# Merged dense stage: the far product in two groups of 32 rows of TensorE, x of eight of 16 nodes added on TensorE through the identity

## The chip, the cores and the metric

The kernel runs on one core of a Trainium2 chip. The metric is the device time of one execution in microseconds (us). Before the change the median of three runs is 2134.66 us (2127.3 to 2135.53). A core has five engines, each with its own queue of instructions: TensorE (PE; its weight loads are shown apart as PEld), VectorE (DVE), ScalarE (ACT), GpSimd (POOL) and SyncE (SP), which here issues the DMAs. They meet only through semaphores. TensorE writes to PSUM; everything else lies in SBUF or in HBM.

## The reference

The network works on 100,000 nodes of 64 features and 25,000 edges (src, dst). It has two parts, each with a layer norm, a ReLU and a residual sum:

```python
edge_index = jnp.stack([src, dst])
h = jnp.maximum(_layernorm(x), 0.0)
x = x + hypergraph(h, edge_index)     # two hypergraph convolutions, W1 b1, W2 b2
h = jnp.maximum(_layernorm(x), 0.0)
x = x + gcn(edge_index, h)            # three GCN layers with batch norm

# hypergraph convolution: 3125 hyperedges
xt = x @ W
e = B_inv[:, None] * segment_sum(xt[node_idx], edge_idx, num_segments=3125)
out = D_inv[:, None] * segment_sum(e[edge_idx], node_idx, num_segments=100000) + b

# GCN layer
h = x @ W
agg = segment_sum(h[src] * (dinv[src] * dinv[dst])[:, None], dst, num_segments=N)
x = _bn(relu(agg + (dinv * dinv)[:, None] * h + b), gamma, beta)
```

`edge_idx` is `dst`, which runs up to 100,000 while there are 3125 hyperedges. An index beyond the last hyperedge reads the last row of `e`. So for most members of a node the second convolution adds the same row, `e2_last`. A node's share of that row is (number of its members beyond the last hyperedge) / (number of its members); the kernel calls this the node's far share.

## The kernel before

The program runs stages one after another, each closed by a barrier over all engines: tables are loaded (`load_tables`), nodes counted (`count_nodes`), the two hypergraph convolutions run over the few edges with a real hyperedge, then comes the merged dense stage (`dense_start`), three passes of messages for the GCN layers, and a last stage that writes the rows. The change touches the dense stage and two places that prepare for it.

**What the dense stage does.** The nodes lie in 49 chunks of 2048 (128 partitions, 16 nodes on each, so 1024 floats in a row). For each chunk it finishes `x` of the first part, stores it in a table of rows, makes the layer norm with ReLU for the nodes without an edge (`lone`), turns the chunk by TensorE and multiplies it by the first GCN weights. Beside it GpSimd gathers rows out of the stored table for the 198 tiles of 128 slots that later stages work on.

**One chunk on each engine, in program order** (the orders are written by hand as loops over `i`; line numbers are those of the profile):

- SP: `load(i+2)` brings `x` into one of three buffers `x_in`; `store(i-1)` writes the finished rows; `told(i-3)` counts a chunk as stored for GpSimd; `store_z(i-6)` writes the dense product.
- TensorE: every fourth chunk the far shares of four chunks are transposed into `shares` (L1463). Then `turn(i-3)`, eight transposes of 128 columns (L1482); `far(i+1)`, two matmul calls that multiply a chunk's 17 rows of shares (16 nodes and a row of ones for the bias) by `to_rows`, 512 columns each, into the two banks of the one buffer `far_ps` (L1472); `product(i-4)`, two calls with the GCN weights (L1492). The trace shows each such call as two matmul records, so `far` and `product` have four a chunk each.
- VectorE, `centre(i)`: the add of `x_in` and `far_ps` into `rows`, 1024 columns (L1358); the sum over each node's features (L1361); the deviation from the mean, a SCALAR_TENSOR_TENSOR (L1364). Then `lone(i-2)`: reciprocal, a product, and a second SCALAR_TENSOR_TENSOR (L1374 to L1376). Then `variance(i-1)`, the sum of the squares (L1369).
- ScalarE: two small columns of the row table (L1397); every fourth chunk the copy of `shares` out of PSUM (L1406); the root of a variance (L1410); ReLU of the dense product with its moments (L1426, L1433); two copies of the transposed chunk out of PSUM (L1418); the square of the deviation (L1440).
- GpSimd: 33 steps of six gathers (L1304); a step waits until the chunks that its rows come from are stored.

The order around the change is set by three semaphores. `far_ready` tells that `far_ps` is full: the add waits for it. `x_ready` tells that the add is done: `far` of the next chunk, the reduction, the store and the load into the same `x_in` wait for it. `cols_ready` tells that ScalarE's columns are written: the store waits for it.

In `load_tables` GpSimd fills column 16 of `far_share` with ones (L239). In `count_nodes` VectorE writes the shares into the other 16 columns (L518), within a row of steps that each wait for the one before (`step` is a `Chain`).

Of the kernel before, what the change touches and what calls it, by code (L numbers as in the profile page):

```python
# [23 lines left out]
XW = F + 2  # L24
SKIP_ROW = 30000
# [40 lines left out]
class Net:  # L66


    def __init__(self, nc, ctx, args):
# [51 lines left out]
        self.far_share = sb("far_share", [P, NC, G + 1])  # L121
# [31 lines left out]
def load_tables(net):  # L153

    nc, a = net.nc, net.args
    with ExitStack() as ctx:
# [24 lines left out]
        with nc.Block() as block:  # L181
# [49 lines left out]
            def _(pool):  # L231
# [7 lines left out]
                nc.gpsimd.memset(net.far_share[:, :, G:G + 1], 1.0).then_inc(consts_ready, 1)  # L239
# [82 lines left out]
def count_nodes(net, tables):  # L322
# [3 lines left out]
    with ExitStack() as ctx:  # L326
# [84 lines left out]
        with nc.Block() as block:  # L411
# [53 lines left out]
            def _(dve):  # L465
# [51 lines left out]
                step(nc.vector.reciprocal(inverse, members[:, :]))  # L517
                nc.vector.tensor_tensor(net.far_share[:, :, 0:G], far.rearrange("p (c g) -> p c g", g=G),  # L518
# [730 lines left out]
def dense_start(net, marks, slots):  # L1249
# [6 lines left out]
    SHARES = 4  # L1256
    with ExitStack() as ctx:
# [15 lines left out]
        shares = [sb(f"shares{k}", [G + 1, SHARES * P]) for k in range(2)]  # L1273
        to_rows, b2_row = sb("to_rows", [G + 1, G, F]), sb("b2_row", [G + 1, F])
# [5 lines left out]
        constants = 3  # L1280
# [6 lines left out]
        def over_nodes(t):  # L1287
            return t.rearrange("p (o f) -> p o f", o=1).broadcast_to([t.shape[0], G, F])

        def flat(t):  # L1290
            return t[:, :, :].rearrange("p g f -> p (g f)")

        with nc.Block() as block:
# [15 lines left out]
            @block.sync  # L1309
            def _(sp):  # L1310
                def load(c):
                    if c >= XB:
                        sp.wait_ge(m.x_ready.sem, m.x_ready.at(c - XB + 1))
                    sp.dma_start(flat(x_in[c % XB]), chunk_of(x1, c)).then_inc(m.z_in[c % XB].sem, 16)

                def store(c):
                    sp.wait_ge(m.x_ready.sem, m.x_ready.at(c + 1))
                    sp.wait_ge(m.cols_ready.sem, m.cols_ready.at(c + 1))
                    sp.dma_start(chunk_of(table, c), flat(rows[c % EB])).then_inc(m.z_out[c % EB].sem, 16)

                def told(c):
                    sp.wait_ge(m.z_out[c % EB].sem, m.z_out[c % EB].at(16 * (c // EB + 1)))
                    sp.sem_inc(m.chunks_out.sem, 1)

                def store_z(c):
                    sp.wait_ge(m.z_ready.sem, m.z_ready.at(2 * c + 2))
                    sp.dma_start(net.z[c, :, :], z[c % ZB][:, :]).then_inc(m.queue_rows[c % ZB].sem, 16)

                for c in range(2):
                    load(c)  # L1330
                for i in range(NC + 7):
                    if i + 2 < NC:
                        load(i + 2)
                    if 1 <= i <= NC:
                        store(i - 1)
                    if 3 <= i < NC + 3:
                        told(i - 3)
                    if 6 <= i < NC + 6:
                        store_z(i - 6)
                for k in range(ZB):  # L1340
                    sp.wait_ge(m.queue_rows[k].sem, m.queue_rows[k].at(16 * len(range(k, NC, ZB))))

            @block.vector
            def _(dve):
                step = Chain(dve, m.dve_step.sem, m.dve_step.at(0))
                part = slice(0, G + 1)
                step(nc.vector.tensor_tensor(to_rows[:, :, :], over_nodes(net.e2_last[part, :]), over(net.ident[part, 0:G]), ALU.mult))
                step(nc.vector.tensor_scalar(b2_row[:, :], net.conv_b[1][part, :], net.ident[part, G:G + 1], None, ALU.mult))
                step(nc.vector.tensor_tensor(to_rows[:, :, :], to_rows[:, :, :], over_nodes(b2_row[:, :]), ALU.add))
                assert step.n == constants  # L1350

                def centre(c):
# [38 lines left out]
            def _(act):  # L1391
                def columns(c):
# [3 lines left out]
                    for n, values in enumerate((net.dinv, net.table_row)):  # L1396
                        last = nc.scalar.activation(rows[k][:, :, F + n:F + n + 1], values[:, c * G:(c + 1) * G].rearrange("p (g o) -> p g o", o=1),  # L1397
                                                    ACT.Copy)
                    last.then_inc(m.cols_ready.sem, 1)

                def take_shares(q):
# [4 lines left out]
                    nc.scalar.activation(shares[q % 2][:, 0:width], shares_ps[0:G + 1, 0:width], ACT.Copy).then_inc(m.shares_ready.sem, 1)  # L1406
# [51 lines left out]
            def _(pe):  # L1458
                def turn_shares(q):
                    if q:  # L1460
                        pe.wait_ge(m.shares_ready.sem, m.shares_ready.at(q))
                    for c in range(SHARES * q, min(SHARES * (q + 1), NC)):
                        last = nc.tensor.transpose(shares_ps[0:G + 1, c % SHARES * P:(c % SHARES + 1) * P], net.far_share[:, c, :], net.ident[:, :])  # L1463
# [779 lines left out]
```

## Time and profile before

| what | value |
|---|---|
| median of three runs | 2134.66 us |
| the profiled execution | 2119.84 us |
| its span, first to last instruction | 2118.1 us |
| granted TensorE clock, mean over the span | 0.805 |
| busy over the span: PE, DVE, ACT, POOL | 68%, 58%, 43%, 54% |
| the dense stage, first add to last add of VectorE | 487.64 to 792.93 us |

Busy shares are of the whole span, in which stages with different limits follow one another; what the change meets is the dense stage alone. The granted clock is a share of full speed: 1.00 is TensorE at 2.4 GHz, 0.50 at 1.2 GHz, and a mean between them is time spent at either. In a timeline a row gives start, duration, engine, line, operation and tiles, the number of merged instructions (x4), and in brackets how long the engine was idle before it and who ended the wait. `slot_s` stands there for `rows`, `x_in` and the deviations too, which are views of that one buffer.

### The profile page before, as it was taken

How to read it: one execution, taken by the hardware profiler on the slowest of the kernel's cores; microseconds unless marked ns; L12 is line 12 of the kernel's file. 1: busy time of each engine (PE TensorE's matmuls, PEld its weight loads, DVE VectorE, ACT ScalarE, POOL GpSimd, SP SyncE). 2: the span in 40 equal slices, each digit the busy share in tenths (PEclk: the TensorE clock that was granted, in tenths of full speed). 3: DMA queues.
4: the chain of work that ended last, by engine and by line, in shares of the span. 5: the costliest groups of instructions: out<-in, count | busy, mean ns of one | idle time of the engine just before them, and what ended most of it. 6: DMA issues, size and time to landing. Idle time of an engine off the chain costs nothing. (4 is left out here: it accounts for less than half of the span.)

```text
span 2118.1 us, 27602 instructions
## 1 busy us (share of the span) xinstructions
PE 1434.7 (68%) x7560; PEld 1000.0 (47%) x7560; DVE 1226.7 (58%) x2797; ACT 915.8 (43%) x2323; POOL 1141.0 (54%) x1100
## 2 busy tenths in 40 slices
PE   1887201027888882788888899999799999333331
PEld 0444101023444441676767677777577777222220
DVE  5877633327999993676677344444455554554441
ACT  1999000003888884344444244444334443222220
POOL 4000033533788786777730477771077775277675
PEclk9999655555888886899899899999899999555555
DMA  6993112116888874433320377777456665799993
GB/s 160 331 408 145 23 19 22 19 19 188 268 262 267 271 249 149 104 49 47 47 36 21 98 191 186 185 189 182 142 176 218 209 206 167 271 330 336 328 322 119
DMA packets 191785, 368.37 MB, mean 174 GB/s; under 512 B 101854, under 2 KB 116069, under 8 KB 188071
## 3 DMA queue, kind: packets, MB, share of 16 engines
q1 hardware_dynamic: 134708, 333.40, 48.1%
q0 software_dynamic: 36768, 23.08, 7.3%
q10 hardware_dynamic: 20179, 10.35, 1.8%
q8 instruction: 57, 0.93, 0.2%
q14 instruction: 73, 0.60, 0.1%
HBM read 191.61 MB, written 212.40 MB: 191 GB/s over the span
## 5 line engine op out<-in xcount | busy, mean ns | idle before, releaser
L1805 POOL DMA_INDIRECT slot_s<-slot_rows,slot_from_i x392 | 396.2, 1011 | 304.1 <-POOLq L1792 185.2
L1304 POOL DMA_INDIRECT slot_g<-node_floats,slot_node_i x198 | 250.7, 1266 | 97.4 <-issue 64.0
L1956 PE MATMUL p_sums<-p_hot,slot_s 128*66 128x256 f32 x784 | 248.5, 400 | 65.9 <-DVE p_hot L1848 63.8
L2181 POOL DMA_INDIRECT out<-slot_g,slot_node_i x198 | 197.7, 998 | 125.1 <-SPq L2098 66.3
L1957 PE MATMUL p_sums<-ident,slot_g 128*66 128x128 f32 x1176 | 232.7, 281 | 0.0
L1801 POOL DMA_INDIRECT slot_s<-node_floats,slot_src_i x196 | 191.9, 979 | 68.7 <-issue 59.4
L1860 DVE TENSOR_TENSOR slot_g<-p_r,slot_share 128x128 f32<-128x128 f32 x297 | 86.6, 292 | 230.3 <-ACT p_r L1913 230.2
L2135 PE MATMUL fr_ps<-ident,slot_s 128*128 128x128 f32 x392 | 96.2, 428 | 173.4 <-ACT slot_s L2123 173.4
L1905 ACT ACTIVATE p_turn<-p_sums 66x512 f32<-66x512 f32 x196 | 116.4, 594 | 203.4 <-PE p_sums L1957 203.4
L1957 PEld LDWEIGHTS p_sums<-ident,slot_g 128*66 128x66 f32 x1176 | 162.7, 143 | 67.5 <-issue 10.9
L1967 PEld LDWEIGHTS p_prod<-slot_slot_w,p_turn 66*128 66x128 f32 x1188 | 171.5, 200 | 48.4 <-issue 45.9
L1985 PE MATMUL p_m_ps<-p_z,slot_dense_w 128*128 128x512 f32 x392 | 186.3, 598 | 0.0
L1913 ACT ACTIVATE p_r<-p_prod 128x128 f32<-128x128 f32 x297 | 81.9, 276 | 212.8 <-PE p_prod L1970 127.7
L1967 PE MATMUL p_prod<-slot_slot_w,p_turn 66*128 66x64 f32 x1188 | 172.6, 269 | 1.4 <-ACT p_turn L1907 1.4
L2135 PEld LDWEIGHTS fr_ps<-ident,slot_s 128*128 128x128 f32 x392 | 77.0, 223 | 192.5 <-ACT slot_s L2123 192.5
L2123 ACT ACTIVATE slot_s<-slot_s,slot_offset,slot_factor 128x512 f32<-128x512 f32 x98 | 74.4, 807 | 196.1 <-DMA slot_s<-node_floats 194.3
L1976 PE MATMUL slot_gram<-slot_g,p_r 128*128 128x130 f32 x594 | 134.5, 309 | 4.9 <-DVE slot_g L1860 4.8
L1956 PEld LDWEIGHTS p_sums<-p_hot,slot_s 128*66 128x66 f32 x784 | 99.5, 144 | 74.5 <-DVE p_hot L1848 58.1
L1472 PE MATMUL ds_far_ps<-ds_to_rows,ds_shares 17*128 17x512 f32 x196 | 113.1, 702 | 31.7 <-DVE slot_s L1358 29.8
L672 POOL DMA_INDIRECT h_got<-x_rows,h_src_i x7 | 7.3, 1036 | 236.2 <-issue 235.9
L2151 DVE TENSOR_TENSOR slot_s<-fr_ps,slot_s 128x512 f32<-128x512 f32 x98 | 67.6, 691 | 107.0 <-PE fr_ps L2135 104.0
L1492 PE MATMUL ds_m_ps<-ds_turned,gcn_w 128*128 128x512 f32 x196 | 123.9, 766 | 3.0 <-ACT ds_z L1426 2.9
(436 smaller groups left out, 3136.6 us busy)
## 6 DMA issues: line engine op xcount, KB each, us to landing
p_z<-z_units SPq DMA_DIRECT2D x98, 512.0 KB, 4.6
z_units<-p_z SPq DMA_DIRECT2D x98, 512.0 KB, 3.1
node_floats<-zero SPq DMA_DIRECT2D x21, 1232.0 KB, 31.9
node_floats<-slot_s SPq DMA_DIRECT2D x49, 528.0 KB, 4.9
slot_s<-node_floats SPq DMA_DIRECT2D x49, 528.0 KB, 6.8
slot_s<-x_rows SPq DMA_DIRECT2D x49, 512.0 KB
z_units<-ds_z SPq DMA_DIRECT2D x49, 512.0 KB
slot_s<-z_units SPq DMA_DIRECT2D x49, 512.0 KB, 5.3
```

Of the source, the lines that this page charges most:

```text
L1304: pool.indirect_dma_start(out=slots.g[:, n, :], out_offset=None, in_=net.rows[:, :], in_offset=bass.IndirectOffsetOnAxis(ap=slots.node_i[: ...
L1492: nc.tensor.matmul(m_ps[h][:, :], net.gcn_w[0][:, :], turned[c % 2][:, h * 512:(h + 1) * 512], start=True, stop=True).then_inc(m.unit_done ...
L1801: pool.indirect_dma_start(out=slots.s[:, t, :], out_offset=None, in_=net.rows[:, :], in_offset=bass.IndirectOffsetOnAxis(ap=slots.src_i[:, ...
L1805: pool.indirect_dma_start(out=slots.s[:, t, 0:GW], out_offset=None, in_=table[:, :], in_offset=bass.IndirectOffsetOnAxis(ap=slots.from_i[: ...
L1905: nc.scalar.activation(turn[p % TURNS][:, :, :, :], sum_view(p), ACT.Copy).then_inc(m.turn_ready.sem, 1)
L1956: nc.tensor.matmul(view[:, j, :, :], slots.s[:, 2 * p + j, :], hot[p % HOTS][:, j, :, :], start=True, stop=False)
L1957: last = nc.tensor.matmul(view[:, j, 0, :], slots.g[:, 2 * p + j, :], net.ident[:, :], start=False, stop=True)
L1967: last = nc.tensor.matmul(prod[p % 2][:, j * F:(j + 1) * F], turn[p % TURNS][:, j, 0, :], slots.slot_w[:, 0, :], start=True, stop=True)
L1976: nc.tensor.matmul(slots.gram[:, 0:2 * GW], r[p % GRAMS][:, :, :].rearrange("p t f -> p (t f)"), slots.g[:, 2 * p:2 * p + 2, 0:GW], start= ...
L1985: nc.tensor.matmul(m_ps[h][:, :], slots.dense_w[:, :], z[k][:, h * 512:(h + 1) * 512], start=True, stop=True).then_inc(m.unit_done.sem, 1)
L2135: t = nc.tensor.transpose(ps[2 * (c % 2) + h][:, j % 4 * P:(j % 4 + 1) * P], normed[c % 2][:, j * P:(j + 1) * P], net.ident[:, :])
L2181: pool.indirect_dma_start(out=out[:, :], out_offset=bass.IndirectOffsetOnAxis(ap=slots.node_i[:, n:n + 1], axis=0), in_=slots.g[:, n, 0:F] ...
```

## The change

`far_share` gets 64 columns a chunk instead of 17: the 16 shares and ones at columns 0 to 31, and the same again at 32 to 63. Transposed, the shares of a chunk stand on 17 partitions from 0 and on 17 partitions from 32. `to_rows` holds on the first group what the first eight nodes need, on the second group what the last eight need, 512 columns each. So the two calls of `far` read different groups of 32 rows of TensorE. A third call then adds `x` of the last eight nodes: the identity times 512 columns of `x_in`, on top of the second bank.

VectorE adds `x` and `far_ps` for the first eight nodes only. ScalarE copies the second bank into `rows` behind its two columns, and `cols_ready` now tells of that copy. New waits: `far` waits for the copy of the chunk before and for its `x`; the reduction waits for the copy; the load into an `x_in` buffer waits for `far`, which reads it too.

Core of the diff (the calls `quad(h)` give 17 partitions from 32h):

```diff
-        self.far_share = sb("far_share", [P, NC, G + 1])
+        self.far_share = sb("far_share", [P, NC, 2 * QUAD])
...
-                nc.gpsimd.memset(net.far_share[:, :, G:G + 1], 1.0).then_inc(consts_ready, 1)
+                nc.gpsimd.memset(net.far_share[:, :, :], 1.0).then_inc(consts_ready, 1)
...
+                step(nc.vector.tensor_tensor(net.far_share[:, :, QUAD:QUAD + G], far.rearrange("p (c g) -> p c g", g=G),
+                                             inverse.rearrange("p (c g) -> p c g", g=G), ALU.mult))
...
                 def load(c):
                     if c >= XB:
                         sp.wait_ge(m.x_ready.sem, m.x_ready.at(c - XB + 1))
+                        sp.wait_ge(m.far_ready.sem, m.far_ready.at(c - XB + 1))
...
-                    nc.vector.tensor_tensor(rows[k][:, :, 0:F], x_in[c % XB][:, :, :], far_ps[:, :].rearrange("p (g f) -> p g f", g=G),
+                    half = slice(0, G // 2)
+                    nc.vector.tensor_tensor(rows[k][:, half, 0:F], x_in[c % XB][:, half, :], far_ps[:, 0:512].rearrange("p (g f) -> p g f", g=G // 2),
                                             ALU.add).then_inc(m.x_ready.sem, 1)
                     dve.wait_ge(m.x_ready.sem, m.x_ready.at(c + 1))
+                    dve.wait_ge(m.cols_ready.sem, m.cols_ready.at(c + 1))
...
-                    last.then_inc(m.cols_ready.sem, 1)
+                    act.wait_ge(m.far_ready.sem, m.far_ready.at(c + 1))
+                    nc.scalar.activation(rows[k][:, G // 2:G, 0:F], far_ps[:, 512:1024].rearrange("p (g f) -> p g f", g=G // 2), ACT.Copy
+                                         ).then_inc(m.cols_ready.sem, 1)
...
                     if c:
                         pe.wait_ge(m.x_ready.sem, m.x_ready.at(c))
+                        pe.wait_ge(m.cols_ready.sem, m.cols_ready.at(c))
+                    pe.wait_ge(m.z_in[c % XB].sem, m.z_in[c % XB].at(16 * (c // XB + 1)))
                     for h in range(2):
-                        last = nc.tensor.matmul(far_ps[:, h * 512:(h + 1) * 512], shares[q % 2][:, c % SHARES * P:(c % SHARES + 1) * P],
-                                                flat(to_rows)[:, h * 512:(h + 1) * 512], start=True, stop=True)
-                    last.then_inc(m.far_ready.sem, 1)
+                        nc.tensor.matmul(far_ps[:, h * 512:(h + 1) * 512], shares[q % 2][quad(h), c % SHARES * P:(c % SHARES + 1) * P],
+                                         flat(to_rows)[quad(h), :], start=True, stop=h == 0)
+                    nc.tensor.matmul(far_ps[:, 512:1024], net.ident[:, :], flat(x_in[c % XB])[:, 512:1024], start=False, stop=True
+                                     ).then_inc(m.far_ready.sem, 1)
```

On TensorE, in the middle of the dense stage, one chunk before the change (`ds_t_ps` are the transposes, `ds_far_ps` the far product, `ds_m_ps` the dense product; in brackets the semaphores that an instruction waits for):

```order
L1482 MATMUL ds_t_ps0<-ident,slot_s 128x128 [waits m_turned_ready,m_lone_ready]
L1482 MATMUL ds_t_ps0<-ident,slot_s 128x128 x3
L1482 MATMUL ds_t_ps1<-ident,slot_s 128x128 [waits m_turned_ready]
L1482 MATMUL ds_t_ps1<-ident,slot_s 128x128 x3
L1472 MATMUL ds_far_ps<-ds_to_rows,ds_shares0 128x512 [waits m_x_ready,m_shares_ready]
L1472 MATMUL ds_far_ps<-ds_to_rows,ds_shares0 128x512
L1492 MATMUL ds_m_ps0<-ds_turned1,gcn_w0 128x512 [waits m_z_ready,m_turned_ready]
L1492 MATMUL ds_m_ps1<-ds_turned1,gcn_w0 128x512 [waits m_z_ready,m_turned_ready]
```

And the same chunk after it:

```order
L1497 MATMUL ds_t_ps0<-ident,slot_s 128x128 [waits m_turned_ready,m_lone_ready]
L1497 MATMUL ds_t_ps0<-ident,slot_s 128x128 x3
L1497 MATMUL ds_t_ps1<-ident,slot_s 128x128 [waits m_turned_ready]
L1497 MATMUL ds_t_ps1<-ident,slot_s 128x128 x3
L1486 MATMUL ds_far_ps<-ds_to_rows,ds_shares0 128x512 [waits m_cols_ready,m_z_in1,m_x_ready,m_shares_ready]
L1486 MATMUL ds_far_ps<-ds_to_rows,ds_shares0 128x512
L1488 MATMUL ds_far_ps<-slot_s,ident 128x512
L1507 MATMUL ds_m_ps0<-ds_turned1,gcn_w0 128x512 [waits m_z_ready,m_turned_ready]
L1507 MATMUL ds_m_ps1<-ds_turned1,gcn_w0 128x512 [waits m_z_ready,m_turned_ready]
```

The place of `far` in the order is the same; it has one call more, through `ident`, and two waits more.

On ScalarE, the same chunk before (`slot_s` are the two columns of the row table, `ds_spread` the root, `ds_z` the ReLU):

```order
L1440 ACTIVATE ds_square1<-slot_s 128x1024 [waits m_root_in,m_dev_ready]
L1397 ACTIVATE slot_s<-dinv 128x16 [waits m_z_out0]
L1397 ACTIVATE slot_s<-table_row 128x16
L1410 ACTIVATE ds_spread2<-ds_spread2,eps 128x16 [waits m_root_in]
L1426 ACTIVATE ds_z1,slot_moments<-ds_m_ps0,gcn_b 128x512 [waits m_unit_done,m_queue_rows1]
```

And after:

```order
L1452 ACTIVATE ds_square1<-slot_s 128x1024 [waits m_root_in,m_dev_ready]
L1407 ACTIVATE slot_s<-dinv 128x16 [waits m_z_out0]
L1407 ACTIVATE slot_s<-table_row 128x16
L1410 ACTIVATE slot_s<-ds_far_ps 128x8x64 [waits m_far_ready]
L1422 ACTIVATE ds_spread2<-ds_spread2,eps 128x16 [waits m_root_in]
L1438 ACTIVATE ds_z1,slot_moments<-ds_m_ps0,gcn_b 128x512 [waits m_unit_done,m_queue_rows1]
```

The copy out of `far_ps` stands between the columns and the root, and waits for `far`. On VectorE no instruction of the loop is added or moved: the add is half as wide and the reduction behind it has one wait more.

## Rows read from the trace of the kernel before

**Rows 1.** Windows, dense stage: busy us of each engine, granted clock, DMA share.

```profile
core 0: us, PE busy (x) PEld busy (x) DVE busy (x) ACT busy (x) POOL busy (x), PEclk, DMA share, GB/s
...
600.00:700.00 100.00, 89.43 (x268) 41.85 (x267) 97.87 (x109) 82.28 (x224) 77.24 (x62) 0.86 0.81 265
```

**Rows 2.** Timeline of one chunk: start us, duration us, engine, line, operation.

```profile
600.85 1.21 DVE L1358 TENSOR_TENSOR slot_s<-slot_s,ds_far_ps 128x1024 f32<-128x1024 f32 x1
600.97 0.31 ACT L1410 ACTIVATE ds_spread<-ds_spread,eps 128x16 f32<-128x16 f32 x1 [1.19 <-DVE ds_spread L1369]
...
602.09 1.22 DVE L1361 TENSOR_REDUCE ds_total<-slot_s 128x16 f32<-128x1024 f32 x1
...
602.20 3.21 PE L1472 MATMUL ds_far_ps<-ds_to_rows,ds_shares 17*128 17x512 f32 x4 [1.26 <-DVE slot_s L1358]
602.27 1.00 POOL L1304 DMA_INDIRECT slot_g<-node_floats,slot_node_i  x1 [0.30 <-issue]
...
603.35 1.22 DVE L1364 SCALAR_TENSOR_TENSOR slot_s<-ds_total,slot_s 128x1024 f32<-128x1024 f32 x1
...
603.58 1.86 POOL L1304 DMA_INDIRECT slot_g<-node_floats,slot_node_i  x1 [0.30 <-issue]
...
604.98 1.22 DVE L1376 SCALAR_TENSOR_TENSOR slot_s<-slot_s,ds_spread 128x1024 f32<-128x1024 f32 x1
...
605.74 1.33 POOL L1304 DMA_INDIRECT slot_g<-node_floats,slot_node_i  x1 [0.30 <-issue]
...
607.25 1.21 DVE L1358 TENSOR_TENSOR slot_s<-slot_s,ds_far_ps 128x1024 f32<-128x1024 f32 x1
...
607.37 1.00 POOL L1304 DMA_INDIRECT slot_g<-node_floats,slot_node_i  x1 [0.31 <-issue]
```

**Rows 3.** Groups by line, 500 to 780 us: busy us, mean ns, idle before.

```profile
L1358 DVE TENSOR_TENSOR slot_s<-slot_s,ds_far_ps 128x1024 f32<-128x1024 f32 x43 | 52.1, 1211 | 0.0
...
L1418 ACT ACTIVATE ds_turned<-ds_t_ps 128x512 f32<-128x512 f32 x86 | 46.0, 583 | 0.2
...
L1406 ACT ACTIVATE ds_shares<-ds_shares_ps 17x512 f32<-17x512 f32 x10 | 5.9, 588 | 7.9 <-PE ds_shares_ps L1463 7.9
```

**Rows 4.** The page's costliest groups: an add of the last stage.

```profile
L2151 DVE TENSOR_TENSOR slot_s<-fr_ps,slot_s 128x512 f32<-128x512 f32 x98 | 67.6, 691 | 107.0 <-PE fr_ps L2135 104.0
```

**Rows 5.** Timeline, the stage's start and TensorE at the higher clock.

```profile
487.64 1.22 DVE L1358 TENSOR_TENSOR slot_s<-slot_s,ds_far_ps 128x1024 f32<-128x1024 f32 x1 [3.92 <-PE ds_far_ps L1472]
...
489.01 3.75 PE L1472 MATMUL ds_far_ps<-ds_to_rows,ds_shares 17*128 17x512 f32 x4 [1.46 <-DVE slot_s L1358]
...
492.79 1.22 DVE L1358 TENSOR_TENSOR slot_s<-slot_s,ds_far_ps 128x1024 f32<-128x1024 f32 x1 [1.42 <-PE ds_far_ps L1472]
...
523.41 1.98 PE L1492 MATMUL ds_m_ps<-ds_turned,gcn_w 128*128 128x512 f32 x4
...
525.23 1.04 PE L1482 MATMUL ds_t_ps<-ident,slot_s 128*128 128x128 f32 x8
...
526.19 1.98 PE L1472 MATMUL ds_far_ps<-ds_to_rows,ds_shares 17*128 17x512 f32 x4
...
528.10 1.98 PE L1492 MATMUL ds_m_ps<-ds_turned,gcn_w 128*128 128x512 f32 x4
```

**Rows 6.** Windows: dense stage after idle TensorE, and a propagation stage.

```profile
602.00:604.00 2.00, 1.80 (x3) 0.90 (x4) 1.93 (x3) 1.91 (x7) 1.42 (x2) 0.69 0.56 105
...
1300.00:1304.00 4.00, 4.00 (x26) 2.97 (x24) 1.80 (x6) 0.90 (x4) 3.09 (x4) 1.00 0.94 238
```

**Rows 7.** Timeline, the end of the dense stage.

```profile
792.93 1.21 DVE L1358 TENSOR_TENSOR slot_s<-slot_s,ds_far_ps 128x1024 f32<-128x1024 f32 x1
...
824.84 1.00 POOL L1304 DMA_INDIRECT slot_g<-node_floats,slot_node_i  x1 [0.30 <-issue]
...
835.12 0.97 POOL L1801 DMA_INDIRECT slot_s<-node_floats,slot_src_i  x1 [9.29 <-POOLq L1293]
```

**Rows 8.** One line of the counting stage: min, median and max ns.

```profile
L518 DVE TENSOR_TENSOR far_share<-count_pairs x1: 980/980/980, 244.2 to 244.2; 128x784 f32<-128x784 f32 x1
```

More of the change, by code:

```diff
@@ L24 @@
 XW = F + 2
+QUAD = 32
 SKIP_ROW = 30000
@@ L1255, in dense_start @@
     XB, EB, DB, ZB = 3, 4, 4, 3
-    SHARES = 4
+    SHARES, KROWS = 4, QUAD + G + 1
     with ExitStack() as ctx:
@@ L1272, in dense_start @@
         unread = sb("unread", [P, 512])
-        shares = [sb(f"shares{k}", [G + 1, SHARES * P]) for k in range(2)]
-        to_rows, b2_row = sb("to_rows", [G + 1, G, F]), sb("b2_row", [G + 1, F])
+        shares = [sb(f"shares{k}", [KROWS, SHARES * P]) for k in range(2)]
+        to_rows, b2_row = sb("to_rows", [KROWS, G // 2, F]), sb("b2_row", [KROWS, F])
         total, spread = ([sb(f"{n}{k}", [P, G]) for k in range(4)] for n in ("total", "spread"))
@@ L1279, in dense_start @@
         x1, table = node_chunks(net.x1), net.rows.rearrange("(c p g) f -> c p (g f)", p=P, g=G)
-        constants = 3
+        constants = 6
         constants_ready = m.dve_step.at(constants)
@@ L1287, in over_nodes, with quad @@
         def over_nodes(t):
-            return t.rearrange("p (o f) -> p o f", o=1).broadcast_to([t.shape[0], G, F])
+            return t.rearrange("p (o f) -> p o f", o=1).broadcast_to([t.shape[0], G // 2, F])
         def flat(t):
             return t[:, :, :].rearrange("p g f -> p (g f)")
+        def quad(h):
+            return slice(h * QUAD, h * QUAD + G + 1)
         with nc.Block() as block:
@@ L1345, in _ @@
                 step = Chain(dve, m.dve_step.sem, m.dve_step.at(0))
[L1346 to L1349, printed above, removed]
+                for h in range(2):
+                    part, mine = quad(h), slice(h * (QUAD + G // 2), h * (QUAD + G // 2) + G // 2)
+                    step(nc.vector.tensor_tensor(to_rows[part, :, :], over_nodes(net.e2_last[part, :]), over(net.ident[part, mine], G // 2), ALU.mult))
+                    step(nc.vector.tensor_scalar(b2_row[part, :], net.conv_b[1][part, :], net.ident[part, h * QUAD + G:h * QUAD + G + 1], None, ALU.mult))
+                    step(nc.vector.tensor_tensor(to_rows[part, :, :], to_rows[part, :, :], over_nodes(b2_row[part, :]), ALU.add))
                 assert step.n == constants
@@ L1396, in columns @@
                     for n, values in enumerate((net.dinv, net.table_row)):
-                        last = nc.scalar.activation(rows[k][:, :, F + n:F + n + 1], values[:, c * G:(c + 1) * G].rearrange("p (g o) -> p g o", o=1),
-                                                    ACT.Copy)
-                    last.then_inc(m.cols_ready.sem, 1)
+                        nc.scalar.activation(rows[k][:, :, F + n:F + n + 1], values[:, c * G:(c + 1) * G].rearrange("p (g o) -> p g o", o=1),
+                                             ACT.Copy)
+                    act.wait_ge(m.far_ready.sem, m.far_ready.at(c + 1))
+                    nc.scalar.activation(rows[k][:, G // 2:G, 0:F], far_ps[:, 512:1024].rearrange("p (g f) -> p g f", g=G // 2), ACT.Copy
+                                         ).then_inc(m.cols_ready.sem, 1)
                 def take_shares(q):
@@ L1405, in take_shares @@
                     width = min(SHARES, NC - SHARES * q) * P
-                    nc.scalar.activation(shares[q % 2][:, 0:width], shares_ps[0:G + 1, 0:width], ACT.Copy).then_inc(m.shares_ready.sem, 1)
+                    nc.scalar.activation(shares[q % 2][:, 0:width], shares_ps[0:KROWS, 0:width], ACT.Copy).then_inc(m.shares_ready.sem, 1)
                 def root(c):
@@ L1462, in turn_shares @@
                     for c in range(SHARES * q, min(SHARES * (q + 1), NC)):
-                        last = nc.tensor.transpose(shares_ps[0:G + 1, c % SHARES * P:(c % SHARES + 1) * P], net.far_share[:, c, :], net.ident[:, :])
+                        last = nc.tensor.transpose(shares_ps[0:KROWS, c % SHARES * P:(c % SHARES + 1) * P], net.far_share[:, c, 0:KROWS], net.ident[:, :])
                     last.then_inc(m.share_turned.sem, 1)
```

## The prediction

> **What bounds the kernel now.** I first read the table of engines and its 40 slices: no engine is busy for most of the whole span, so each stage has its own limit. The chain that ended last covers only the last stage and names no line of this change. So I went to the merged dense stage alone, by windows, and then to its timeline.
>
> In the windows [rows 1] the reader is to see VectorE: 97.87 of 100 us busy, while ScalarE has 82.28 and TensorE 89.43 at a mean granted clock of 0.86. In the timeline [rows 2] the adds of two neighbouring chunks start at 600.85 and 607.25, so a chunk takes 6.40 us. ScalarE idles 1.19 us a chunk until VectorE's reduction, so its own work is 6.40 - 1.19 = 5.21 us. TensorE idles 1.26 us until the add has freed `far_ps`.
>
> The end of the stage is not VectorE's, though. Its last add is at 792.93, the last of GpSimd's 198 gathers at 824.84, and GpSimd's next work comes 9.29 us of idle time after that [rows 7]. So a faster VectorE helps only if the gathers follow. The timeline shows what drives them [rows 2]. A gather takes 1.00 us and 0.30 us passes before the next. Of the four in a chunk, two stretch to 1.86 and 1.33: they start at 603.58 and 605.74, inside the two SCALAR_TENSOR_TENSORs at 603.35 and 604.98, and each ends 0.87 us after that instruction (604.57 + 0.87, 606.20 + 0.87). The add and the reduction stretch none. Four gathers with their gaps are 1.00 + 1.86 + 1.33 + 1.00 + 4 x 0.30 = 6.39 us: GpSimd is locked to VectorE's rhythm, four gathers a chunk.
>
> **The change, part by part.**
> VectorE: the add goes from 1024 to 512 columns. It takes 1211 ns now [rows 3]; an add of that kind with one operand in PSUM, 512 wide, takes 691 ns in the last stage [rows 4]. That removes 0.52 us a chunk. The reduction behind it waits for a second semaphore. A satisfied wait should cost about what the first one does, the 0.03 us between the add's end and the reduction (602.06 to 602.09 [rows 2]); I take 0.04, bounds 0 and 0.1. VectorE's chunk: 6.40 - 0.52 + 0.04 = 5.92 us.
>
> ScalarE: one copy of 512 columns out of PSUM more, 0.58 us by the copy of `t_ps` [rows 3], making 5.21 + 0.58 = 5.79 us. Every fourth chunk there is the copy of the shares, 588 ns [rows 3], so 0.15 us a chunk on average and 5.94 us in all. ScalarE thus stands level with VectorE. The copy is issued behind the two columns, ahead of the root. If `far` is late, root, relu and the copies of `t_ps` queue behind it, and VectorE's reciprocal waits for the root; but that reciprocal comes 3.1 us after the chunk's add starts, so some 2 us of lateness are covered. I take 5.94 us for the steady chunk.
>
> TensorE: at the higher clock the starts of the rows give 1.82 us for the dense product (523.41 to 525.23), 0.96 for the transposes, 1.91 for `far` (526.19 to 528.10) [rows 5]: 4.69 us a chunk. `far` is four matmul records; the two calls over 17 rows stay four, and the identity adds two of the same 512 columns: 2 x 1.91 / 4 = 0.96, so 5.65 us. That fits under 5.94, with 0.3 us left in place of 1.26. At the lower clock it doesn't fit: `far`'s four records alone take 3.75 us there [rows 5].
>
> The two halves of `far` now lie in different groups of 32 rows, and the rows of before show them one behind the other [rows 5]. The Trainium skill ("TensorE: Matmul & The Clock Gate", Part 3) says that matmuls in different row groups run concurrently. By it one record of four would vanish beside another, 0.48 us, and TensorE's chunk would be 5.2 us; the sum is made without it.
>
> The clock: between 602 and 604, right after the idle 1.26 us, the grant falls to 0.69 on its way from the 2.4 to the 1.2 GHz level; in the propagation stage, where TensorE is busy 4.00 of 4.00 us, it is 1.00 [rows 6]. With less idle time per chunk I expect few falls. Each one that is left makes `far` late; what the 2 us of slack doesn't cover, I price at 1.5 us in all, bounds 0 and 10.
>
> The new waits of `far`: the one for `x` is for a load issued two chunks ahead (about 12 us), the one for ScalarE's copy is met when the add's is, since the copy comes no later than the add plus 0.6 us and TensorE has product and transposes between. Behind `far` on TensorE stand the product and the next transposes. SP's load waits for `far` too, which is always earlier than the add it waits for already: nothing.
>
> Start of the stage: TensorE begins at the lower clock, and add, `far`, add is a closed loop of 492.79 - 487.64 = 5.15 us [rows 5]. There the identity costs 2 x 3.75 / 4 = 1.9 us, the shorter add gives 0.5 back: +1.4 us for three chunks, about +4, and the constants in six steps instead of three some +0.6. Against it, a busier TensorE may get the higher clock earlier. I take +2.5, bounds -1 and +8.
>
> Counting stage: one more product like the 980 ns one [rows 8], in a row of VectorE steps that each wait for the one before: +0.9, bounds 0 and 1. The wider memset of `far_share` is hidden by the edge loads, for which VectorE and TensorE stand at that time; uncovered it would be at most 4 x 0.98 = 3.9 us, for four times the elements of that product [rows 8]. Transposing 49 columns of shares instead of 17 leaves the moving side at 128: nothing.
>
> GpSimd: with a period of 5.9 us a gather blocked by the second SCALAR_TENSOR_TENSOR ends 0.87 us behind it, the next two start 1.17 and 2.47 us behind it, and the first of the next pair starts 6.40 - 0.52 - (606.20 - 603.35) = 3.03 us behind it. So two still fit, the following two are blocked as now, and it stays four a chunk. The gathers' end moves with VectorE's.
>
> **The sum.** Some 42 chunks in the steady state: 42 x (6.40 - 5.94) = 19.3 us saved; given back 2.5 + 0.9 + 1.5 = 4.9. Net -14.4 us. The profiled execution took 2119.84 us (span 2118.1) and would take 2105.4. The median of the timed runs is 2134.66, 14.8 above it, and I move it by the same amount: 2120 us.
>
> **Rivals.**
> 1. *Three engines that wait for one another.* VectorE, ScalarE and TensorE would all stand at 5.7 to 5.9 us of work in a 5.9 us chunk with one `far_ps`. For it: the margins above are 0.0 and 0.3 us. Against it: 2 us of slack in most of the waits. At 6.2 us a chunk: 42 x 0.2 = 8.4 saved, 4.9 given back: 2131.
> 2. *TensorE's clock doesn't recover, and it becomes the bound: slower.* At the granted 0.86 [rows 1] its chunk is now 4.69 / 0.86 = 5.5 us, under 6.40; with the identity 5.65 / 0.86 = 6.57, over it. 42 x 0.17 = 7, plus 4.9 less the 1.5 already in it: 2145. It decides below a grant of 5.65 / 6.40 = 0.88. For it: the grant falls every few chunks today. Against it: an engine that is the bound doesn't idle, and then the grant is 1.00 [rows 6].
> 3. *Hidden anyway.* The gathers keep their 1.6 us for another reason than the two VectorE instructions (the DMA rings, say). Then the stage ends where it does, moved by its later start: about 2138. Against it: the 0.87 us behind each of the two.
> 4. *GpSimd falls out of its rhythm.* If the second free gather started later than the 3.03 us above (0.56 us of margin), only three would fit in a chunk, and 42 x 1.30 = 55 us would be left after VectorE's end, less 14: 2175.
>
> **How the numbers follow.** Forecast 0.52 (2110 to 2125), rival 1 0.21, rival 2 0.13, rival 3 0.09, rival 4 with all else 0.05. The predicted time is the forecast's, 2120. The range goes from 2108 (steady chunk of 5.85, no loss at the start) to 2140, over rivals 1 and 3; it leaves out rivals 2 and 4. A half per cent, 10.7 us, is about what a measurement of this kernel can tell from no change: faster means under 2124. Nearly all of the forecast and a little of rival 1 lie there: 0.52. Within: rivals 1 and 3 and the forecast's edge: 0.31. Slower: 0.17.
>
> **What the profile will show.** Right: the DVE add at about 690 ns, adds 5.9 us apart, no idle time on VectorE ahead of its reduction; the granted clock of the stage well above 0.9; four gathers between neighbouring adds, two of them stretched; the last gather some 15 us earlier after the first add. Wrong: VectorE waiting for `far` or for the copy; a grant of 0.86 or less with adds 6.4 us or more apart; three gathers a chunk.

## The result and the profile after

| | before | after |
|---|---|---|
| first set of runs, medians of four | 2130.98 us | 2105.86 us |
| ratio, 95% interval | | 0.988 [0.985, 0.991] |
| profiled execution, span | 2119.84, 2118.1 us | 2105.01, 2103.3 us |
| dense stage, first load to last gather | 343.9 us | 323.6 us |

Faster, by 25 us in this set, 1.2%. 2120 us was forecast, 2108 at the least. In the changed kernel the half add is L1367, ScalarE's copy L1410, `far` L1486, the identity L1488, the gathers L1310.

The window of the dense stage, for [rows 1]: the same columns.

```profile
core 0: us, PE busy (x) PEld busy (x) DVE busy (x) ACT busy (x) POOL busy (x), PEclk, DMA share, GB/s
600.00:700.00 100.00, 87.36 (x326) 40.71 (x322) 97.67 (x120) 96.78 (x261) 74.82 (x65) 0.98 0.88 290
```

VectorE is as busy as before (97.67 of 100 us), ScalarE now nearly as busy (96.78, where it was 82.28), and TensorE's granted clock is 0.98 (nearly all at 2.4 GHz) where it was 0.86. One chunk, for [rows 2]:

```profile
604.17 0.59 ACT L1410 ACTIVATE slot_s<-ds_far_ps 128x512 f32<-128x512 f32 x1
604.75 0.68 DVE L1367 TENSOR_TENSOR slot_s<-slot_s,ds_far_ps 128x512 f32<-128x512 f32 x1
604.87 0.31 ACT L1422 ACTIVATE ds_spread<-ds_spread,eps 128x16 f32<-128x16 f32 x1
604.88 0.99 POOL L1310 DMA_INDIRECT slot_g<-node_floats,slot_node_i  x1 [0.30 <-issue]
...
605.47 1.22 DVE L1371 TENSOR_REDUCE ds_total<-slot_s 128x16 f32<-128x1024 f32 x1
...
605.53 1.13 PE L1486 MATMUL ds_far_ps<-ds_to_rows,ds_shares 17*128 17x512 f32 x4 [0.68 <-DVE slot_s L1367]
...
606.17 0.99 POOL L1310 DMA_INDIRECT slot_g<-node_floats,slot_node_i  x1 [0.30 <-issue]
...
606.59 1.13 PE L1488 MATMUL ds_far_ps<-slot_s,ident 128*128 128x512 f32 x2
606.72 1.23 DVE L1374 SCALAR_TENSOR_TENSOR slot_s<-ds_total,slot_s 128x1024 f32<-128x1024 f32 x1
...
607.47 1.34 POOL L1310 DMA_INDIRECT slot_g<-node_floats,slot_node_i  x1 [0.30 <-issue]
...
608.35 1.22 DVE L1386 SCALAR_TENSOR_TENSOR slot_s<-slot_s,ds_spread 128x1024 f32<-128x1024 f32 x1
...
609.12 1.33 POOL L1310 DMA_INDIRECT slot_g<-node_floats,slot_node_i  x1 [0.30 <-issue]
...
610.62 0.68 DVE L1367 TENSOR_TENSOR slot_s<-slot_s,ds_far_ps 128x512 f32<-128x512 f32 x1
```

Neighbouring adds stand 610.62 - 604.75 = 5.87 us apart, 0.53 less than before. `far`'s four records take 1.13 us, not the 1.98 of [rows 5], and TensorE still waits 0.68 us for the add. ScalarE's copy starts ahead of the add, ends 0.67 us before the add does and delays nothing here. There are still four gathers a chunk, two stretched, which end 0.86 and 0.88 us behind the two SCALAR_TENSOR_TENSORs (606.72 + 1.23 + 0.86 = 607.47 + 1.34). They are now 0.99 + 0.99 + 1.34 + 1.33: the shorter chunk took its 0.53 us out of the first stretch, 1.86 before.

The groups from 500 to 790 us, for [rows 3], and the start and the end of the stage, for [rows 5, 7]:

```profile
L1371 DVE TENSOR_REDUCE ds_total<-slot_s 128x16 f32<-128x1024 f32 x46 | 56.1, 1220 | 3.6 <-ACT slot_s L1410 2.1
...
L1367 DVE TENSOR_TENSOR slot_s<-slot_s,ds_far_ps 128x512 f32<-128x512 f32 x46 | 31.2, 678 | 0.0
L1410 ACT ACTIVATE slot_s<-ds_far_ps 128x512 f32<-128x512 f32 x46 | 27.4, 595 | 1.0 <-PE ds_far_ps L1488 1.0
```

```profile
487.14 0.69 DVE L1367 TENSOR_TENSOR slot_s<-slot_s,ds_far_ps 128x512 f32<-128x512 f32 x1 [4.23 <-PE ds_far_ps L1488]
...
487.94 2.08 PE L1486 MATMUL ds_far_ps<-ds_to_rows,ds_shares 17*128 17x512 f32 x4 [0.89 <-DVE slot_s L1367]
...
489.95 2.08 PE L1488 MATMUL ds_far_ps<-slot_s,ident 128*128 128x512 f32 x2
...
492.06 0.69 DVE L1367 TENSOR_TENSOR slot_s<-slot_s,ds_far_ps 128x512 f32<-128x512 f32 x1 [1.72 <-PE ds_far_ps L1488]
...
769.09 0.68 DVE L1367 TENSOR_TENSOR slot_s<-slot_s,ds_far_ps 128x512 f32<-128x512 f32 x1
...
803.08 1.00 POOL L1310 DMA_INDIRECT slot_g<-node_floats,slot_node_i  x1 [0.30 <-issue]
813.35 0.97 POOL L1816 DMA_INDIRECT slot_s<-node_floats,slot_src_i  x1 [9.27 <-POOLq L1299]
```

At the lower clock (0.50 granted from 487 to 494 us, the 1.2 GHz level) `far` fell from 3.75 to 2.08 us, so that `far` and identity together take 4.1, and the loop from add to add is 4.92 us where it was 5.15.

Where the time went, from the timelines of two traces of before and three of after (the later ones are the runs below); the steps are those between SP's first load, VectorE's adds and the last gather, and the change is that of the means:

| us | before | after | change | forecast |
|---|---|---|---|---|
| first load to first add | 6.71, 6.72 | 7.66, 7.67, 7.67 | +0.95 | +0.6 |
| first to seventh add | 36.41, 35.93 | 33.39, 33.37, 34.43 | -2.4 | +1.9 |
| seventh to last add (42 chunks) | 268.88, 268.86 | 248.57, 249.47, 249.09 | -19.8 | -17.8 |
| last add to last gather | 31.91, 31.89 | 33.99, 32.69, 33.99 | +1.7 | 0 |
| dense stage | 343.9, 343.4 | 323.6, 323.2, 325.2 | -19.7 | -15.3 |

### The profile page after: what moved, and what is told of

It is laid out like the page before. It is cut to its first block and busy times, and to the rows that moved or that the text cites. A ratio compares the mean times of both kernels' runs of the same rounds, so it can differ in the third digit from the quotient of the medians.

```text
span 2103.3 us, 27994 instructions
## 1 busy us (share of the span) xinstructions
PE 1410.1 (67%) x7658; PEld 989.8 (47%) x7658; DVE 1203.0 (57%) x2801; ACT 935.9 (44%) x2372; POOL 1123.6 (53%) x1100
## 5 line engine op out<-in xcount | busy, mean ns | idle before, releaser
L1310 POOL DMA_INDIRECT slot_g<-node_floats,slot_node_i x198 | 229.8, 1161 | 98.1 <-issue 64.0
L1982 PE MATMUL p_prod<-slot_slot_w,p_turn 66*128 66x64 f32 x1188 | 173.2, 270 | 1.4 <-ACT p_turn L1922 1.4
L1881 DVE BATCH_NORM_STATS2 slot_stats<-p_z 128x6 f32<-128x512 f32 x196 | 125.3, 681 | 0.0
L1985 PE MATMUL p_prod<-slot_slot_w,p_turn 66*128 66x64 f32 x784 | 125.2, 284 | 0.0
```

The lines of the kernel that those rows point to most:

```text
L1310: pool.indirect_dma_start(out=slots.g[:, n, :], out_offset=None, in_=net.rows[:, :], in_offset=bass.IndirectOffsetOnAxis(ap=slots.node_i[: ...
L1881: nc.vector.bn_stats(slots.stats[:, 2 * c + h, :], z[c % Z_SLOTS][:, h * 512:(h + 1) * 512]).then_inc(m.counted.sem, 1)
L1982: last = nc.tensor.matmul(prod[p % 2][:, j * F:(j + 1) * F], turn[p % TURNS][:, j, 0, :], slots.slot_w[:, 0, :], start=True, stop=True)
L1985: last = nc.tensor.matmul(prod[p % 2][:, (2 + j) * F:(3 + j) * F], turn[p % TURNS][:, j, 1, :], slots.slot_w[:, 1, :], start=True, stop=True)
```

## The experiments

The runs of one set share a chip, so a kernel is compared with before in its own set; in the four sets before had medians of 2130.98, 2124.16, 2131.24 and 2127.93 us. Theory A and Theory B are those of the expectation quoted above each result.

**Is it 25, 20 or 15 us?** The unchanged kernels once more, for their times and traces.

> The changed kernel once more, beside the kernel before on one chip. The first pair of traces shows the dense stage 20.4 us shorter and the unchanged message passes 5.4 us longer; the timed runs show 25 us. Theory A (the gain is what the dense stage lost, the message passes only vary from run to run): ratio 0.988 to 0.992, 17 to 25 us faster; in its trace the stage's first add to its last gather takes 316 us as in the first trace (before 337), and the message passes lie anywhere between 976 and 985 us. Theory B (the message passes became slower by the change, through what it leaves in memory or in the clock): they take 983 us again, and the gain is 15 us.

> The kernel before once more, for a second trace of it. Theory A (the message passes vary from run to run): dense stage from its first add to its last gather 337 us again within 2, message passes somewhere between 978 and 990 us. Theory B (they were 978 us before and 983 after because of the change): 978 us again.

> The changed kernel beside the next ones on one chip. Theory A (the gain is 20 us of the dense stage): 18 to 24 us faster than before, ratio 0.989 to 0.9915; first add to last gather 315 to 317 us.

After: 2105.4 us, ratio 0.991 [0.989, 0.994], and 2105.85 us, 0.991 [0.989, 0.994]: 19 and 22 us by the medians, 19 by both ratios. From the last gather to the end of the span, code that the change does not touch, before took 1293.3 and 1300.4 us, after 1300.2, 1294.4 and 1288.8. Theory A: that part varies by itself, and the first pair of traces happened to catch it 7 us apart. The gain is the dense stage's 19.7 us, less what the counting stage gives back (below).

**The row groups.** The first edit puts both calls on rows 0 to 16, the second leaves only the two groups of the change.

```
one_group:    matmul(far_ps[:, h*512:(h+1)*512], shares[quad(0), ...], flat(to_rows)[:, h*512:(h+1)*512])
groups_only:  the kernel before, with quad(h) in far; no identity, no copy on ScalarE, add over 16 nodes
```

> The changed kernel with both calls of the far product on the same group of rows, one behind the other; identity, ScalarE's copy and the half add stay. Theory A (VectorE's shorter add gives the gain in the steady state; the two row groups beside each other only give TensorE room): at the higher clock far takes 1.98 us again in place of 1.13, TensorE's chunk is 5.65 us against a period of 5.9, so the adds stay 5.9 us apart; only the start loses, 3.75 + 1.9 against 4.1 us a chunk for some six chunks, about 6 to 9 us. Time 6 to 12 us above the changed kernel. Theory B (the room is what keeps the period at 5.9 and the granted clock at 0.98): TensorE is the bound, periods of 6.2 us or more, a mean grant below 0.95, and most of the gain is gone: 15 to 25 us above the changed kernel, level with before.

> The kernel before with nothing but the far product in two groups of rows: no identity, no copy by ScalarE, the add over all 16 nodes. Theory A: far is 0.85 us shorter, but VectorE stays the bound with adds 6.40 us apart; only the start gains, about 3 us by a shorter loop at the lower clock, or loses some by more idle time of TensorE: within 0 to 5 us of before. Theory B (TensorE's shorter far carries the gain): 12 us or more faster than before, adds closer than 6.2 us.

`one_group` took 2112.9 us, 0.994 [0.992, 0.997], 7.5 above after; `groups_only` 2122.75 us, 0.999 [0.997, 1.001], no difference. The stage's start of `one_group`, and its window:

```profile
493.55 0.69 DVE L1367 TENSOR_TENSOR slot_s<-slot_s,ds_far_ps 128x512 f32<-128x512 f32 x1 [5.97 <-PE ds_far_ps L1488]
...
494.35 3.74 PE L1486 MATMUL ds_far_ps<-ds_to_rows,ds_shares 17*128 17x512 f32 x4 [0.89 <-DVE slot_s L1367]
...
498.03 2.07 PE L1488 MATMUL ds_far_ps<-slot_s,ident 128*128 128x512 f32 x2
...
500.14 0.69 DVE L1367 TENSOR_TENSOR slot_s<-slot_s,ds_far_ps 128x512 f32<-128x512 f32 x1 [3.38 <-PE ds_far_ps L1488]
...
600.00:700.00 100.00, 97.43 (x318) 46.73 (x317) 95.27 (x118) 95.32 (x258) 75.22 (x65) 0.98 0.89 289
```

The loop is 6.59 us, 1.44 above before's 5.15: the +1.4 that the forecast gave it. It lasts the three chunks of the forecast (6.59, 6.64, 6.64), though before's third took 6.41 already. So the working of this loop was right for one group, and fails for two. In the steady state TensorE is 97% busy, yet adds stay 5.87 us apart; four chunks are late (7.36 three times, 6.71), where after has two or three. `groups_only` keeps 6.40 us, and its dense stage of 340.5 us is 3 us shorter than before's, all of it ahead of the seventh add. Theory A in both runs.

**What sets 5.87 us.** Three edits to after: no identity; no identity and one group, so that only half add and copy remain; half of VectorE's sum of squares.

```
half_variance:  tensor_reduce(spread[c % 4], square[c % 2][:, :, 0:F // 2], AX.X, ALU.add)
```

> The changed kernel without the identity matmul (x of the last eight nodes of 16 is left out; its load and everything else stay). Theory A (VectorE sets the steady state, TensorE has 0.7 us to spare a chunk): adds 5.87 us apart as now, only the start is shorter, 3.7 to 4.3 us a chunk in place of 4.95 for the first two; 1 to 4 us faster than the changed kernel. More idle time on TensorE may bring the granted clock of the stage back from 0.97 to about 0.85, which costs nothing then. Theory B (TensorE's chunk or its clock sets the steady state): adds 5.6 us apart or less, 10 us or more faster; or, if the identity is what keeps the clock up, adds above 6 us and slower.

> The changed kernel with both calls of far on one group of rows and without the identity (x of the last eight nodes is left out): of the change only the half add and ScalarE's copy are left. Theory A (these two give the steady state; row groups and identity only move TensorE, which has room): adds 5.87 us apart, the granted clock near 0.85, first add to last gather 314 to 321 us, so within 5 us of the changed kernel. Theory B (the room on TensorE that the row groups give is needed, or the clock that the identity keeps up): adds above 6.1 us, 10 us or more slower than the changed kernel.

> The changed kernel with VectorE's sum of squares over 32 of 64 columns (the other half of the squares is left out of the variance): some 0.5 us less on VectorE a chunk, 5.35 us. Theory A (VectorE is the bound of the changed stage, ScalarE's instructions start before the ones ahead of them end, so that its chunk is 5.57 us and 5.69 with its share of the copy of the shares, not the 5.94 that I forecast): adds 5.6 to 5.7 us apart, 6 to 11 us faster than the changed kernel. Theory B (ScalarE or the three engines together hold the period): adds stay 5.85 us or more apart and the time within 3 us. In either case VectorE idles ahead of its reduction, waiting for ScalarE's copy.

The windows of `no_identity` and of `copy_alone`:

```profile
600.00:700.00 100.00, 78.52 (x286) 36.19 (x285) 96.74 (x118) 95.55 (x258) 76.06 (x66) 0.91 0.88 288
```

```profile
600.00:700.00 100.00, 91.83 (x288) 43.93 (x286) 96.46 (x120) 95.56 (x258) 75.60 (x64) 0.90 0.89 287
```

Both keep adds 5.87 us apart at a grant of 0.9, where after has 0.98. `no_identity`: 2102.23 us, 0.986 [0.984, 0.989]; its stage is 6.6 us shorter than after's mean, more than the 1 to 4 expected, 2.0 of it ahead of the first add and 3.5 in a shorter tail. `copy_alone`: 2107.27 us, 0.991 [0.989, 0.993], beside 2105.85 for after; its stage took 326.6 us, 17 less than before's mean where after's mean is 19.7 less. The half add and ScalarE's copy alone are nearly the whole gain.

`half_variance` took 2102.32 us, 0.986 [0.983, 0.989]. Its adds are 5.57 us apart, and 6.04 in each fourth chunk, the one with the copy of the shares: 5.69 on average, as expected. A timeline of ScalarE and VectorE, and VectorE's group there:

```profile
599.70 0.60 ACT L1410 ACTIVATE slot_s<-ds_far_ps 128x512 f32<-128x512 f32 x1
...
600.40 1.22 DVE L1371 TENSOR_REDUCE ds_total<-slot_s 128x16 f32<-128x1024 f32 x1 [0.26 <-ACT slot_s L1410]
...
605.27 0.60 ACT L1410 ACTIVATE slot_s<-ds_far_ps 128x512 f32<-128x512 f32 x1
```

```profile
L1371 DVE TENSOR_REDUCE ds_total<-slot_s 128x16 f32<-128x1024 f32 x18 | 22.0, 1220 | 6.7 <-ACT slot_s L1410 6.7
```

With less on VectorE, ScalarE is the bound, at 5.57 us from copy to copy; the reduction waits for it in all 18 chunks. VectorE therefore sets 5.87 in the changed kernel, and ScalarE has 0.18 us to spare on average; in the chunk with the copy of the shares it has none (6.04).

**The tail behind the last add.** The sums and the scale, spread over columns as second operands of VectorE's two SCALAR_TENSOR_TENSORs, are put into a PSUM bank that this stage leaves unused, in after and in before; then SP's news of a stored chunk comes earlier.

```
-  total = [sb(f"total{k}", [P, G]) for k in range(4)]
+  total, scaled = ([slots.gram[:, (4*n+k)*G:(4*n+k+1)*G] for k in range(4)] for n in range(2))
told_early:
-  if 3 <= i < NC + 3: told(i - 3)        # ahead of store_z
+  if 1 <= i <= NC: told(i - 1)           # behind store_z
```

> The changed kernel with the two small tiles that VectorE's two SCALAR_TENSOR_TENSORs spread over 64 columns (the sums, and the scale) in PSUM, so that each of the two reads only one operand of SBUF. Theory A (a gather stretches while VectorE reads both operands from SBUF, as in these two and not in the add, which has one in PSUM): all four gathers of a chunk take 1.00 us, GpSimd keeps up with the chunks, the time from the last add to the last gather falls from 33 us to 15 to 22 us, and the kernel is 10 to 18 us faster than the changed one. The Trainium skill (SBUF - State Buffer, on the port pair that VectorE and GpSimd share) says the same. Theory B (they stretch for the length of these two instructions or for what they write): gathers of 1.33 us as now, and within 3 us of the changed kernel.

> The kernel before with the same two small tiles in PSUM and nothing else. Adds stay 6.40 us apart by both theories. Theory A: gathers of 1.00 us, the end of the stage 10 to 18 us sooner by a tail of 15 to 22 us in place of 32, so 10 to 18 us faster than before. Theory B: within 3 us of before.

> The changed kernel with SP telling GpSimd of a stored chunk two chunks sooner (behind the z store of the same step, as soon as the store has landed). Theory A (in the changed kernel GpSimd's gathers, stretched by VectorE, are themselves the limit until the end, so earlier news of chunks only starts them sooner and they fall behind again): first gather about 11 us sooner, the last one 0 to 6 us sooner. Theory B (the end is set by when the last chunks are told): last gather 8 to 12 us sooner, the kernel as much faster.

> Both together: the small tiles in PSUM and SP's earlier news. With the small tiles in PSUM alone GpSimd had 1.00 us gathers, waited 2.3 to 3.7 us for SP ahead of most groups of six, and 24 gathers (31 us) stood behind the last such wait. Told two chunks sooner, the last 24 start up to 11.7 us sooner, and at the end the last one or two groups wait for the last chunk, some 5 us behind its add, then 6 to 12 gathers of 1.30 us: 13 to 21 us from the last add to the last gather where there were 26. Theory A (SP's news is the limit there): 5 to 11 us faster than with the small tiles alone, 12 to 18 faster than the changed kernel. Theory B (something else, the landing of the stores for one, holds it): within 3 us of the small tiles alone.

A timeline of `small_in_psum` (its two instructions are L1376 and L1388):

```profile
604.30 1.00 POOL L1312 DMA_INDIRECT slot_g<-node_floats,slot_node_i  x1 [0.30 <-SPq L1332]
...
604.51 1.22 DVE L1376 SCALAR_TENSOR_TENSOR slot_s<-slot_gram,slot_s 128x1024 f32<-128x1024 f32 x1
...
605.60 0.99 POOL L1312 DMA_INDIRECT slot_g<-node_floats,slot_node_i  x1 [0.30 <-issue]
...
606.14 1.22 DVE L1388 SCALAR_TENSOR_TENSOR slot_s<-slot_s,slot_gram 128x1024 f32<-128x1024 f32 x1
...
606.90 0.99 POOL L1312 DMA_INDIRECT slot_g<-node_floats,slot_node_i  x1 [0.30 <-issue]
```

Gathers that start inside the same two instructions take 0.99 us now, and all 198 have a mean of 997 ns (after: 1161). The stretch came from the second operand in SBUF. The Trainium skill ("SBUF — State Buffer", Who interferes with whom) says that a VectorE instruction with two SBUF inputs contends with a GpSimd instruction that reads SBUF, and that one with at most one SBUF input, outside the two-port modes, does not; the rows agree. The size was forecast too large: the tail fell to 26.0 us in both, not to 15 to 22. `small_in_psum`: 2097.35 us, 0.984 [0.982, 0.987], with a dense stage of 316.9 us, 7 less than after's mean; `before_small_in_psum`: 2123.2 us, 0.996 [0.994, 0.998], 8 faster where 10 to 18 was expected.

`told_early` took 2102.11 us, 0.989 [0.986, 0.992], which its interval does not tell from after. The first gather came 12.8 us behind the first add (18.3 in after), 5.5 us sooner where about 11 were expected, and the last one 310.6 us behind it, where the three traces of after have 315.5 to 317.5. The whole row of gathers moved by 5 to 7 us and kept its four a chunk: it did not fall back again, as Theory A had it, nor move by the 8 to 12 us of Theory B. With both edits VectorE's last add, the last gather and the next work of GpSimd are:

```profile
772.68 0.68 DVE L1369 TENSOR_TENSOR slot_s<-slot_s,ds_far_ps 128x512 f32<-128x512 f32 x1
...
792.00 1.00 POOL L1312 DMA_INDIRECT slot_g<-node_floats,slot_node_i  x1 [0.30 <-issue]
802.83 0.97 POOL L1818 DMA_INDIRECT slot_s<-node_floats,slot_src_i  x1 [9.83 <-POOLq L1301]
```

A tail of 19.3 us, and 2091.55 us, 0.985 [0.981, 0.988], 14 us under after's 2105.85 in the same set, within Theory A's 12 to 18. Whether it is faster than `small_in_psum`, which has 0.984 in another set, the times don't tell; its dense stage is 5.5 us shorter (311.4 us).

## Why the prediction was wrong, point by point

The mechanism held: VectorE's shorter add sets the chunk, and the gathers follow it. What failed are terms of the sum. The largest is the last step, which moved a profiled execution to a median by 14.8 us. Next come the start, forecast at +2.5 us and measured at -1.5, and ScalarE's 5.94 us, where the steady chunk is VectorE's 5.87.

- **VectorE's chunk: right.** 5.92 was forecast and 5.87 measured; the add is 678 ns instead of 691, and the second wait costs nothing that shows: the reduction starts 0.04 us behind the add's end, where it was 0.03.
- **ScalarE's chunk, "5.94 us for the steady chunk": too large.** I added durations, 5.21 + 0.58 + 0.15, and took the 5.21 to the end of ScalarE's last instruction. But its instructions start before the one ahead has ended: the copy lasts 0.59 us, and in the late chunk below the root starts 0.48 us behind the copy's start. About 0.11 us less on each of the two makes 5.57, which `half_variance` measures, and 5.69 with the shares, below VectorE's. The steady chunk is worth 42 x 0.07 = 2.9 us more than forecast. The Trainium skill ("ScalarE: Activation LUTs", What ACT_TABLE_LOAD costs) gives the overlap of neighbouring ACTIVATEs as some 93 ns; this trace shows about 0.11 us.
- **Start of the stage, "+2.5": the wrong sign.** "The sum is made without it", I wrote of the two row groups beside each other. They do run so: 1.13 us for 1.98, and 2.08 for 3.75. That is the rule of the Trainium skill ("TensorE: Matmul & The Clock Gate", Part 3), that matmuls in different row groups run concurrently, which I had set aside. I also took it to be worth one record of four, 0.48 us; with two calls beside each other two records of four can vanish, and 0.85 us did (1.98 - 1.13). Ahead of the first add and to the seventh the change is -1.5 us, 4 less than forecast. `one_group` gives the forecast's own loop, and its start is 4.0 us longer than before's (9.40 us to the first add, 37.49 to the seventh). A second part was counted nowhere: from the third add on the chunks ahead of the seventh already take 5.87 us.
- **Counting stage: +0.9 forecast, about +1.2 found.** The two products start 1.01 us apart (243.66 and 244.67 us in after). The first gather behind them waits 234.4 and 234.1 us in the traces of before, 234.9, 235.8 and 235.8 in those of after. With the dense stage's -19.7 that makes -18.5, where the later sets timed 19 and 22 us.
- **The clock: right in direction.** The grant is 0.98. Rival 2 falls because its condition, a grant under 0.88 with the identity in the chunk, did not arise; what the changed kernel would do at such a grant is not shown. In the steady state TensorE is not the bound: even at 97% busy (`one_group`) the adds kept their time, and a grant of 0.90 without the identity (`copy_alone`) cost some 3 us between the seventh add and the last.
- **Late chunks (rival 1): a small part of it is true, by another path than "makes `far` late".** From the seventh add on two or three chunks a run take 0.65 to 2 us more, each a wait of the reduction for ScalarE's copy. Two of them:

```profile
516.36 0.59 ACT L1418 ACTIVATE ds_shares<-ds_shares_ps 49x512 f32<-49x512 f32 x1 [1.95 <-PE ds_shares_ps L1475]
...
520.53 0.68 DVE L1367 TENSOR_TENSOR slot_s<-slot_s,ds_far_ps 128x512 f32<-128x512 f32 x1
...
521.93 0.59 ACT L1410 ACTIVATE slot_s<-ds_far_ps 128x512 f32<-128x512 f32 x1
...
522.41 0.31 ACT L1422 ACTIVATE ds_spread<-ds_spread,eps 128x16 f32<-128x16 f32 x1
...
522.63 1.22 DVE L1371 TENSOR_REDUCE ds_total<-slot_s 128x16 f32<-128x1024 f32 x1 [1.42 <-ACT slot_s L1410]
...
587.46 0.59 ACT L1418 ACTIVATE ds_shares<-ds_shares_ps 49x512 f32<-49x512 f32 x1 [1.05 <-PE ds_shares_ps L1475]
...
593.72 1.22 DVE L1371 TENSOR_REDUCE ds_total<-slot_s 128x16 f32<-128x1024 f32 x1 [0.70 <-ACT slot_s L1410]
```

  The window just ahead of the second, with the columns of [rows 1]:

```profile
583.00:586.00 3.00, 3.00 (x5) 1.20 (x4) 2.93 (x5) 2.93 (x8) 2.39 (x3) 0.50 0.89 305
```

  Together 2 to 3 us a run, 1.5 forecast. `far` is done in time, in both 2.6 us ahead of the copy; it is the transposes of the shares, once in four chunks, that come late. In the three traces of after each of the seven late chunks follows a copy of the shares (L1418) that waited 1.05 to 3.57 us for them, and that wait comes just behind a stretch at the 1.2 GHz level (a grant of 0.50 from 583 to 586 us). The other copies of the shares from the seventh add on waited for nothing, and a fall of the clock in other chunks made none late. ScalarE, at 6.04 us in such a chunk, then brings its next copy late. Nor do the "2 us of lateness" cover it: they were counted to VectorE's reciprocal, but the reduction waits for the copy first, and there the slack is 605.47 - 604.76 = 0.7 us. This is read from traces; no run moved the transposes.
- **The gathers: right, with a longer tail.** Four a chunk, two stretched, the end moving with VectorE (rivals 3 and 4 fall). The tail grew by 1.7 us: 24 gathers stood behind the last add in both traces of before, 26, 25 and 26 in those of after. In each of these traces GpSimd stands still ahead of its 114th gather, here in before and in after:

```profile
695.76 0.99 POOL L1304 DMA_INDIRECT slot_g<-node_floats,slot_node_i  x1 [4.15 <-issue]
...
682.10 0.99 POOL L1310 DMA_INDIRECT slot_g<-node_floats,slot_node_i  x1 [5.78 <-issue]
```

  That pause is 4.15 and 3.26 us in before and costs two gathers; it is 5.78, 5.27 and 5.93 us in after and costs four, three and four. The profile doesn't show what it waits for ("issue" names no releaser). `told_early` shows that the tail also follows from how far behind the gathers start.
- **From the profiled run to the median, "I move it by the same amount": the largest miss.** That step added 14.8 us, the distance of one profiled execution to a median of three. It is no constant: after's three profiled executions lie 0.85, 4.9 and 9.6 us under their medians, and before's second one lies 4.6 us above. The unchanged code behind the stage varies by 12 us between traces. So 2120 is before's 2134.66 less 14.4, and of the 14.1 us between 2120 and 2105.86 some 4 are the two stages' (18.5 against 14.4). Another 3.7 are the base, which a fourth run took to 2130.98, and 6.6 are this set's 25.1 us above the 18.5 of the traces. The later sets' 19 and 22 us put most of those two down to spread from run to run: bad luck, not the change. On the other sets' medians, 2124 to 2131, the same -14.4 gives 2110 to 2117.
- **The low end of 2108.** Its own terms don't give it: a chunk of 5.85 saves 42 x 0.55 = 23.1 us, the counting stage and the late chunks give back 2.4, and 2134.66 - 20.7 is 2114. The time lies under both.

## What to carry to other kernels

Where an engine's instructions follow one another without a wait, take its chunk from start to start, not as a sum of durations. Small matmuls that can be put on different groups of rows shortened a loop that runs at the lower clock (4.92 us for 6.59 in `one_group`), and gave nothing in the steady state, where TensorE had room. When a wait is given some slack, count it to the first instruction that waits. When GpSimd's gathers lie beside VectorE's instructions, look at how many operands those read from SBUF before blaming the DMA.

## What the hardware showed that I had not expected

Four records of 17 rows took 55 to 57% of their time when laid on two row groups, at the higher level of the clock (1.13 of 1.98 us) and at the lower (2.08 of 3.75). Two small broadcast operands moved from SBUF to PSUM took 0.34 us each off two of four gathers, and VectorE's own instructions stayed at 1.22 us. A fall of TensorE's clock (a grant of 0.50 from 583 to 586 us) delayed VectorE two chunks later, by 0.70 us, and only falls with the transposes of the shares right behind them did so.
